# ScalarE casts A ahead of the values, v and A tiles move by 160 bytes, and cond's projection goes behind x W of batch 0

**Trace summary.** How to read it: one execution, slowest core, us unless ns; L and a number is a source line. 1 busy time by engine, 2 the same in 40 slices (tenths; PEclk the granted TensorE clock), 3 DMA queues, 4 the chain that set the end, 5 groups by cost and what they waited for, 6 DMA issues and landing times.

```text
span 240.9 us, 5538 instructions
## 1 busy us (share of the span) xinstructions
PE 236.0 (98%) x2003; PEld 234.2 (97%) x2003; DVE 165.6 (69%) x418; ACT 153.4 (64%) x400; POOL 120.6 (50%) x101
## 2 busy tenths in 40 slices
PE   7999999999999999999999999999999999999994
PEld 7999999999999999999999999999999999999993
DVE  2377778766766777667668766676787667667683
ACT  4545566667766666776666667766666777665763
POOL 2474166554456664444666554456665544562240
PEclk9999999999999999999999999999999999999999
DMA  6910435456454535454444555535535455353304
GB/s 223 355 41 0 123 103 161 144 174 175 131 155 133 167 143 167 163 176 146 120 148 145 164 164 167 174 96 174 168 135 158 152 173 168 81 187 105 110 12 174
DMA packets 32714, 35.26 MB, mean 146 GB/s; under 512 B 4016, under 2 KB 19632, under 8 KB 32688
## 3 DMA queue, kind: packets, MB, share of 16 engines
q1 hardware_dynamic: 32256, 34.75, 45.8%
q10 hardware_dynamic: 432, 0.17, 0.3%
HBM read 18.65 MB, written 16.25 MB: 145 GB/s over the span
## 4 chain that ended last, share of the span: by engine, by line
ACT 50%; DVE 26%; PE 10%; issue 7%; DMA 4%; SPq 1%; POOL 1%; DVEq 0%
ACT a_cut L560 13%; DVE x_l L640 10%; ACT x_h L530 8%; ACT e_nat L550 8%; ACT t_h L536 8%; DVE neg_max L666 7%; ACT a_h L545 6%; ACT v_h L541 5%; PE o_ps L289 3%; DVE exp_bias L675 3%; DVE neg_top L673 3%; DVE r_den L679 2%; PE t_ps L289 1%; DMA we_in<-in_we_rows 1%; DMA a_keys<-a_dram 1%
## 5 line engine op out<-in xcount | busy, mean ns | idle before, releaser
L252 POOL TENSOR_TENSOR a_l<-a_keys,a_h 128x512 fp32r<-128x512 f32 x30 | 38.8, 1292 | 93.5 <-ACT a_h L545 93.4
L550 ACT ACTIVATE e_nat<-s_ps,exp_bias 128x256 f32<-128x256 f32 x64 | 29.8, 471 | 64.6 <-DVE exp_bias L675 64.6
L262 POOL TENSOR_TENSOR x_h<-x_col,zeros 128x512 fp32r<-128x512 f32 x31 | 40.0, 1290 | 11.9 <-DMA x_col<-in_x_columns 7.3
L661 DVE STREAM_TRANSPOSE a_blocks<-a_cut 128x512 f32<-128x512 f32 x30 | 21.3, 711 | 33.8 <-ACT a_cut L560 33.7
L264 POOL TENSOR_TENSOR x_l<-x_col,x_h 128x512 fp32r<-128x512 f32 x31 | 40.4, 1303 | 2.4
L560 ACT ACTIVATE a_cut<-e_nat,neg_alpha_p,r_den 128x256 f32<-128x256 f32 x60 | 32.9, 595 | 6.8 <-DVE r_den L679 6.8
L640 DVE SCALAR_TENSOR_TENSOR x_l<-o_ps,rT,x_h 128x256 fp32r<-128x256 f32 x64 | 28.0, 479 | 7.1 <-ACT x_h L530 7.1
L647 DVE SCALAR_TENSOR_TENSOR t_l<-t_ps,h0T,t_h 128x256 fp32r<-128x256 f32 x64 | 28.0, 479 | 2.0 <-ACT t_h L536 1.6
L530 ACT ACTIVATE x_h<-o_ps,rT 128x256 fp32r<-128x256 f32 x64 | 27.2, 482 | 1.9 <-PE o_ps L289 1.4
L536 ACT ACTIVATE t_h<-t_ps,h0T 128x256 fp32r<-128x256 f32 x64 | 26.2, 458 | 1.4 <-PE t_ps L289 1.4
L289 PE MATMUL v_ps<-wv_h,x_h 128*128 128x258 f32 x128 | 26.0, 285 | 0.0
(11 more groups left out here) (113 smaller groups left out, 517.6 us busy)
## 6 DMA issues: line engine op xcount, KB each, us to landing
x_col<-in_x_columns SPq DMA_DIRECT2D x32, 256.0 KB, 3.2
out<-o_sb SPq DMA_DIRECT2D x31, 256.0 KB, 3.3
a_dram<-a_blocks SPq DMA_DIRECT2D x30, 256.0 KB, 2.2
a_keys<-a_dram SPq DMA_DIRECT2D x120, 64.0 KB, 2.0
wv_in<-in_wv_rows SPq DMA_DIRECT2D x2, 256.0 KB, 5.8
wk2T_in<-in_wk_columns SPq DMA_DIRECT2D x1, 257.0 KB, 4.9
we_in<-in_we_rows SPq DMA_DIRECT2D x1, 256.0 KB, 3.2
wp_in<-in_wp_rows SPq DMA_DIRECT2D x1, 256.0 KB, 3.7
```

Source lines behind the costliest of these rows:

```text
L252: nc.gpsimd.tensor_tensor(a_l[:, i % 2].rearrange("p k (s b j) -> p (k s) b j", s=ST, b=QB), keys_of(i), a_h[:, i % 2].bitcast(F32).rearra ...
L262: nc.gpsimd.tensor_tensor(x_h[:, j % 2], x_col[:, j % NX], zeros[:], ALU.add).then_inc(xh_done, 1)
L550: last = activation(e_nat[:, s, :], s_ps[:, s, :], ACT.Exp, bias=exp_bias[:, s:s + 1], accum_out=den[:, s:s + 1])
```

**Starting point.**

| | before |
|---|---|
| time, median of 2 runs | 244.19 us |
| profiled execution's own time | 242.68 us |
| its span in the profile | 240.9 us |
| TensorE matmuls busy | 236.0 us, 98% |
| VectorE busy | 165.6 us, 69% |
| ScalarE busy | 153.4 us, 64% |
| GpSimd busy | 120.6 us, 50% |
| chain that ended last | ACT 50%, DVE 26%, PE 10%, issue 7%, DMA 4% |
| granted TensorE clock | 1.00 in every stretch |

**Task.**

```python
u      = gelu(cond @ W_proj + b_proj)
x1     = x + (u @ W_u)[:, None, :] + x @ W_e          # W_u, W_e: the halves of weight_matrix
Q1, K1 = cond @ Wq1 + bq1, cond @ Wk1 + bk1           # the same for every row of a batch
Q2, K2 = x1 @ Wq2 + bq2, x1 @ Wk2 + bk2
V      = concat([cond, x1], -1) @ Wv + bv
A      = softmax(Q2 @ K2.T / 16) - alpha * softmax(Q1 @ K1.T / 16)
out    = x1 + A @ V
```

**Modification.** In each period ScalarE casts a_h of batch i - 1 before v_h of batch i + 1. The tile gap_behind_t (40 fp32 values, 160 bytes a partition) is gone, so v_h, v_l and all tiles declared behind them begin 160 bytes lower. At the start cond's projection u is issued behind all twelve matmuls of rows_of_x1(0), no longer between its second and third group, and there are 16 fillers in place of 15.

```diff
-        gap_behind_t = sb("gap_behind_t", [P, 40])
         v_h = sb("v_h", [P, NV, ST, D], F32R)
         v_l = sb("v_l", [P, NV, ST, D], F32R)
...
-        IDLE = 15
+        IDLE = 16
...
                 if i == 0:
-                    pe.wait_ge(ld["cond"], 16)
-                    pe.wait_ge(ld["wp"], 16)
-                    vector_product(u_ps, wp_in, condT).then_inc(prep_pe["u"], 1)
                     pe.wait_ge(prep_sb["wl"], 1)
...
             rows_of_x1(0)
+            pe.wait_ge(ld["cond"], 16)
+            pe.wait_ge(ld["wp"], 16)
+            vector_product(u_ps, wp_in, condT).then_inc(prep_pe["u"], 1)
             pe.wait_ge(ld["wq1"], 16)
...
-                v_high(i + 1)
                 if i >= 1:
                     a_high(i - 1)
+                v_high(i + 1)
```

**After the run.** Slower: a run takes 0.91% more time than it did.

The kernel after the change takes 245.86 us (median of 18 runs, 244.64 to 250.87), the kernel before, timed beside it, 244.0 us (17 runs, 242.8 to 245.28). The ratio is 1.0091, with a 95% interval of 1.0062 to 1.0121: slower by 0.9%, some 2.2 us. The prediction was 244.3 us with a range up to 245.5. The profiled execution of the kernel before, at 242.68 us, was faster than all 17 timed ones, so the two traces lie 3.0 us apart and not 2.2.

A forecast was written before the change was run, and what follows sets the result against it. A loop of ScalarE and VectorE, 6.92 us a period, was taken as the limit, with TensorE hardly shorter. Head +0.25, periods +0.2 and tail -0.3 were summed to about +0.1 us: 244.3 us, range 242.8 to 245.5.

The forecast's parts named there:

- the head: At the start, cond's projection moved into the wait for w_l leaves TensorE waiting: about +0.25 us; the extra filler costs nothing.
- the cast of A was taken to find its data: Swap in the steady periods: ScalarE's sum unchanged, a_h half a microsecond sooner for GpSimd; no term for the keys' DMA.
- the shift that was priced: Steady periods: v_h about 0.52 us later, mostly absorbed; 0 to 0.03 us a period, 0 to 0.8 in all, +0.2 summed.
- The tail: Last full period: a_l ready sooner removes TensorE's 0.21 us wait and a little more, -0.3 us.
- The loop and VectorE's idle time: Steady periods: ScalarE-VectorE loop of 6.92 us sets the limit; VectorE's 0.18 us idle before x_l absorbs the later v_l.
- The strongest other side: Steady periods: TensorE sets the period; moved tiles and earlier a_l take 0.05 us from each of 30, giving 242.7 us.
- The three terms: Whole kernel: +0.25 us head, +0.2 us periods and -0.3 us tail, summed in the forecast to about +0.1 us.

**Why the prediction was wrong.**

**The main cause.** The keys of A go through DRAM and do not always land in time for ScalarE's cast of them. The change put that cast ahead of v's, so it is due about half a microsecond sooner, and ScalarE then waits with v and x behind it. The time of a period is set by a loop through ScalarE and VectorE (6.92 us) that has nothing to spare, so each wait is added to the end. With the cast of A taken from a constant tile, so that ScalarE waited for no transfer and A's high part was left out of the product, and all else of the change in place, the kernel fell from 1.0091 of the kernel before to 1.0002, 243.22 us, though four sets of keys landed 0.17 to 1.99 us after the cast had started. The same edit in the kernel before took only 0.1% off (0.9986), so it is not the edit as such that is fast. The swap alone, with nothing else of the change, cost 1.0050 (about 1.2 us), with four waits of 0.45 to 0.95 us for the keys in its trace; the trace after the change has two, of 0.48 and 0.93 us, and periods of 7.58 and 7.97 us there. The rest of the 2.2 us remains with the old order of the casts put back (1.0036, 0.9 us); by that kernel's trace it is the head's 0.3 to 0.4 us and late keys, which the old order meets too.

**The step that failed: the cast of A was taken to find its data.** The prediction counted for the swap only that v_h moves back and a_h forward, put +0.2 us on that (0 to 0.8 allowed), and gave the DMA of the keys no term at all. The periods without late keys did not change, so the shift that was priced cost nothing; the swap cost 1.2 us through the waits that were not. The trace before had the numbers. In it one set of keys was issued from 101.52 us over 2.44 us:

```profile
101.52 2.44 SPq L215 DMA_DIRECT2D a_keys<-a_dram  x4
```

The last of these four issues starts at 103.52 us and lands 2.2 us later, at 105.75 (the profile counts a landing from the start of its issue). ScalarE's cast was due at 106.75 and would be due at 106.28 after the swap, so this set keeps 0.5 us of its 1.0. But of the 29 sets that the loop casts in this trace, six landed less than 0.47 us before their cast: by 0.11, 0.38, 0.09, 0.45, 0.42 and 0.02 us. What these lack of 0.47 us comes to 1.35 us in all, an estimate from the trace before alone, and close to the 1.2 us that the swap alone cost. The median landing gave no reason for worry, the spread did: such a transfer took 2.0 us at the median and up to 3.5 us in the trace before, 3.9 in the one after.

The Trainium skill, "DMA: Bandwidth & Descriptors", section "Latency and other measured facts", puts an access to HBM at 0.2 us on average and 2 us under high load; landings of 1.8 to 3.9 us for the same 64 KB agree with a spread of that order, but no run here shows what made the late ones late.

**The tail, -0.3 us for a_l ready sooner: the wait went, the time did not.** The prediction had GpSimd get a_h half a microsecond sooner and TensorE's last wait for a_l pay back 0.3 us. GpSimd did get a_h sooner, and TensorE's 0.21 us wait for a_l in the last full period vanished. From the last exponentials to VectorE's last output it was 238.02 - 232.99 = 5.03 us before and 240.15 - 234.99 = 5.16 us after. The -0.3 us of the sum did not come: a wait of TensorE that does not set the period gives nothing back when it is gone.

**The head: right in kind, too small.** TensorE waits 0.40 us for w_l where the projection stood before. The forecast for moving the projection was +0.25 us; the first exponentials came 0.34 us later, and over the traces of other kernels too they start at 20.95 to 21.14 us with the new head and at 20.59 to 20.75 us with the old one. The query projection behind it started at 8.11 us and not 7.85, 0.26 us later, as reckoned from the wait for w_l. The rest came one step on: the Gelu of the projection now ended at 8.78 us, and the product that reads it started at 9.00, 0.89 us behind the query projection where it had been 0.81, so 0.34 us later than before (8.66). The forecast had put no price on the Gelu coming later. In the timed runs this part alone gives 1.0017 (0.9992 to 1.0042), which agrees with it without proving it.

**The loop and VectorE's idle time: right.** The prediction took a loop of ScalarE and VectorE as the limit and the later v_l as just absorbed. Undisturbed periods are 6.92 us before and after, and VectorE's 7.1 us of idle time ahead of x_l fell to 1.5 us: the later v_l was absorbed. The kernel that kept this order and lost only ScalarE's wait for transfers showed no cost of it.

**The strongest other side, that TensorE sets the period and gains 0.05 us in each: refuted.** In the trace after, TensorE did have many periods of 6.86 to 6.87 us, and then lost the gain in a longer step ahead of its first product with t_h (0.2 to 0.3 us for 0.11), for periods of 7.08 or so now and then; the mean stayed that of the loop. That pace came with the moved tiles and not with the earlier a_l: its shortest periods are 6.87 us in all four kernels with the tiles moved, in either order of the casts, and 6.89 us in the kernel before, with the swap alone and with the head alone. It was worth nothing in time: the moved tiles alone measured 1.0004 (0.9977 to 1.0031).

**The sum.** The three terms add up to +0.15 us, and 30 periods of 0.03 us to 0.9 and not 0.8. Neither slip bears on the miss.

**What stays open.** The swap alone is 1.0050, the rest of the change without it 1.0036, and the whole 1.0091; the tiles alone and the head alone are 1.0004 and 1.0017. The intervals hold these together. The rest without the swap met three late sets of keys in its trace, 1.0 us in all, and the kernel before one of 0.14 us, in an execution faster than all its timed ones; whether that is chance or the shifted transfers meet each other a little worse was not settled. Nor is it known what delays a set. In each of the 13 sets that held ScalarE for 0.14 us or more, in all traces together, the last of the four transfers took 2.8 to 3.9 us to land, where the median is 2.0, and in some the store to DRAM ahead of them took up to 3.6 us, for a median of 2.2.

**What to carry to other kernels.**

Before a step that reads a transfer is moved forward in an in-order engine, take from the trace, for every period and not for one, when the transfer landed (start of its last issue plus its time to landing), and compare with the new start of the step; count the periods whose margin is smaller than the move, and add up what they lack. What stands behind the step pays for each late one. If the engine is part of the loop that sets the period, put work whose data is surely there first, and leave the one that depends on DRAM for last, or give its wait to an engine off the loop: with GpSimd alone waiting for the keys (and A's high part left out), four late sets cost one period of 7.45 us for 6.92. Find that loop by the chain of waits and by equal periods, not by busy time: TensorE was 98% busy and not the limit.

**What the runs showed of the hardware that was not expected.**

- Transfers of the same 64 KB, in the same place of the program, took from 1.8 us to 3.9 us to land in the traces before and after (median 2.0). Which batches were hit differed from kernel to kernel, but some came back: of the 13 waits of 0.14 us or more, two were at the first cast, three at the second, two at the 26th (205 to 206 us), three at the 28th (218 to 219 us), and one each at 66, 163 and 177 us.
- TensorE caught up at 6.87 us a period and then lost about 0.2 us at once. The starts of s_ps<-x_h,t_h after the change lie 6.86, 6.87, 6.90, 7.07 us apart, then again 6.87, where those before lie mostly 6.91 to 6.93 apart and never under 6.89. Tiles that begin 160 bytes lower are what gave TensorE these 0.02 us: all four kernels with them have periods of 6.87 us, none of the others has. The Trainium skill, "Perfetto Trace Analysis", section "Identifying the Most-Contended Engine", warns that matmul busy time is a bad measure of how close TensorE is to its limit; this trace agrees, as it says 98% in either kernel.
- A cast of a tile of 128x512 from SBUF took 629 ns behind the cast of v and 612 ns ahead of it, while v's went from 577 to 589 ns: their sum, 1206 and 1201 ns, hardly changed with the order.
